# Moving the split of expert weights between VectorE, ScalarE and POOL, with a fourth row buffer and a new order of steps around the expert blocks

**Profiler page.** How to read it: one execution, slowest core, us unless ns; L and a number is a source line. 1 busy time by engine, 2 the same in 40 slices (tenths; PEclk the granted TensorE clock), 3 DMA queues, 4 the chain that set the end, 5 groups by cost and what they waited for, 6 DMA issues and landing times.

```text
span 445.3 us, 5293 instructions; the slowest of 8 cores (432.6 to 445.3 us)
## 1 busy us (share of the span) xinstructions
PE 319.7 (72%) x1686; PEld 269.6 (61%) x1686; DVE 300.4 (67%) x647; ACT 239.7 (54%) x414; POOL 182.7 (41%) x314
## 2 busy tenths in 40 slices
PE   4400016899788779677771098799779799999997
PEld 1100015478566657555650078589679799999995
DVE  1899998476845878757642868653567965775663
ACT  2799992626225757566636554753037554644520
POOL 4477742438204456555404544384034602422300
PEclk9855556599888898998986577589768778999999
DMA  5899400618843987999713471048942019543001
GB/s 139 321 315 291 138 0 11 245 52 305 223 156 69 285 271 256 279 270 302 209 45 109 126 239 46 0 133 195 211 100 36 2 51 334 184 157 128 1 0 47
DMA packets 18651, 69.93 MB, mean 157 GB/s; under 512 B 3914, under 2 KB 4362, under 8 KB 14730
## 3 DMA queue, kind: packets, MB, share of 16 engines
q1 hardware_dynamic: 15984, 52.07, 38.9%
q0 software_dynamic: 2640, 17.53, 13.0%
HBM read 54.35 MB, written 10.49 MB: 146 GB/s over the span
## 4 chain that ended last, share of the span: by engine, by line
PE 47%; DVE 20%; DMA 9%; issue 7%; ACT 6%; SPq 5%; POOL 5%; ACTq 0%; DVEq 0%; POOLq 0%
PE bank L621 15%; PE bank L651 8%; DVE gr_junk L542 7%; DMA bl_rows<-rows_by_expert 5%; SPq L1691 5%; PE bank L1820 3%; POOL unit_lo L268 3%; PE bank L1914 3%; PE bank L945 2%; PE bank L992 2%; DMA unit_raw<-in_moe_w,ro_weights_at 2%; PE bank L1899 2%; POOL unit_raw L883 2%; DVE unit_lo L268 1%; ACT unit_hi L259 1%
## 5 line engine op out<-in xcount | busy, mean ns | idle before, releaser
L268 POOL TENSOR_TENSOR unit_lo<-unit_raw,unit_hi 128x1024 fp32r<-128x1024 f32 x25 | 64.6, 2585 | 120.5 <-ACT unit_hi L259 120.5
L268 DVE TENSOR_TENSOR unit_lo<-unit_raw,unit_hi 128x1024 fp32r<-128x1024 f32 x50 | 87.1, 1753 | 23.7 <-ACT unit_hi L259 18.2
L259 ACT ACTIVATE unit_hi<-unit_raw 128x1024 fp32r<-128x1024 f32 x50 | 50.0, 1052 | 16.0 <-DMA unit_raw<-in_moe_w,ro_weights_at 16.0
L427 PE MATMUL bank<-ident,gr_sim 128*128 128x128 f32 x32 | 6.4, 390 | 47.5 <-DVE gr_sim L564 47.5
L621 PE MATMUL bank<-ml_xT_hi,unit_hi 128*128 128x256 f32 x128 | 36.9, 288 | 0.0
L621 PE MATMUL bank<-ml_xT_hi,unit_lo 128*128 128x256 f32 x128 | 36.8, 288 | 0.0
L621 PE MATMUL bank<-ml_xT_lo,unit_hi 128*128 128x256 f32 x128 | 36.8, 288 | 0.0
L455 ACT ACTIVATE gr_junk<-gr_sim,gr_mid 128x512 bf16<-128x512 f32 x48 | 34.7, 723 | 3.9 <-POOL gr_mid L497 1.2
L427 PEld LDWEIGHTS bank<-ident,gr_sim 128*128 128x128 f32 x32 | 6.2, 302 | 47.7 <-issue 47.7
L263 ACT ACTIVATE unit_hi<-unit_raw 128x1024 fp32r<-128x1024 f32 x25 | 26.3, 1054 | 8.5 <-PE bank L651 8.5
L992 PE MATMUL bank<-unit_hi,bl_hT_hi 128*128 128x512 f32 x30 | 14.5, 483 | 18.8 <-DVE bl_hT_lo L979 18.8
(11 more groups left out here) (334 smaller groups left out, 999.8 us busy)
## 6 DMA issues: line engine op xcount, KB each, us to landing
unit_raw<-in_moe_w SPq DMA_DIRECT2D x10, 1536.0 KB, 8.9
unit_raw<-in_mlp_w SPq DMA_DIRECT2D x8, 1536.0 KB, 8.7
rows_by_expert<-bl_kept SPq DMA_DIRECT2D x1, 3840.0 KB, 26.7
bl_rows<-rows_by_expert SPq DMA_DIRECT2D x15, 256.0 KB, 5.7
outputs_by_expert<-bl_out SPq DMA_DIRECT2D x15, 256.0 KB, 3.6
at_K<-h_hi SPq DMA_DIRECT2D x8, 256.0 KB, 4.6
unit_hi<-in_values POOLq DMA_DIRECT2D x1, 1056.0 KB, 8.8
unit_lo<-in_values POOLq DMA_DIRECT2D x1, 1056.0 KB, 13.0
```

Of the source, the lines that this page charges most:

```text
L259: act.activation(g["w_hi"][buffer_of(u)][:, part], raw[:, part], ACT.Copy).then_inc(ready, 1)
L268: return eng.tensor_tensor(g["w_lo"][buffer_of(u)][:, part], g["raw"][raw_of(u)][:, part], g["w_hi"][buffer_of(u)][:, part].bitcast(F32), ...
```

**Timings so far.**

| | us |
|---|---|
| measured, median of 3 | 446.01 (444.62 to 450.81) |
| profiled execution, its own time | 447.01 |
| its span, slowest core | 445.3 |
| spans of the 8 cores | 432.6 to 445.3 |
| granted TensorE clock of the cores | 0.816 to 0.838 |

**Computes.**

```python
def _L0_ffn_ref(hidden_states, router_w, w_gate, w_up, w_down, sw_gate, sw_up, sw_down):
    E, TOP_K, H = (8, 2, 256)
    x = hidden_states.reshape(-1, d)
    probs = jax.nn.softmax(x @ router_w, axis=-1)
    topk_w, topk_idx = jax.lax.top_k(probs, TOP_K)
    topk_w = topk_w / jnp.sum(topk_w, axis=-1, keepdims=True)
    g = jnp.einsum('td,edh->teh', x, w_gate)
    u = jnp.einsum('td,edh->teh', x, w_up)
    h = jax.nn.silu(g) * u
    y = jnp.einsum('teh,ehd->ted', h, w_down)
    combine = combine.at[jnp.arange(T)[:, None], topk_idx].add(topk_w)
    routed = jnp.einsum('te,ted->td', combine, y)
    shared = (jax.nn.silu(x @ sw_gate) * (x @ sw_up)) @ sw_down
    return routed + shared
...
x = x + jnp.tanh(g_xattn[0]) * _L0_xattn_ref(ctx_512, _layernorm(x), ...)
x = x + jnp.tanh(g_ffn[0]) * _L0_ffn_ref(_layernorm(x), ...)
x = x + jnp.tanh(g_xattn[1]) * _L1_xattn_ref(_layernorm(x), ctx_512, ...)
x = x + jnp.tanh(g_ffn[1]) * _L1_ffn_ref(_layernorm(x), ...)
```

**Change tried.**

- There are four row buffers (the three staged ones and a fourth; the buffers of the normalised tokens are used again).
- In the blocks POOL copies the hi part of down (`Blocks.split_down`), in place of ScalarE, and VectorE makes gate's lo part from unit 2 on, in place of POOL.
- Around the shared expert, the second group of gate and up goes before the first down, and the first two blocks' rows are turned before the second down; ScalarE and VectorE follow that order.
- Two of the four parts of the attention's query and key weights are split in the last blocks; the other two after the blocks, on VectorE after the additions and norm.
- The gathers wait for the units of raw buffer 0 alone (`slot_done`).

```diff
-STAGED = 3
+STAGED = 4
...
+def slot_done(eng, g, p):
+
+    last = max(w for w in range(MLP_FIRST) if raw_of(w) == p)
+    for done in (g["gate_l"], g["up_l"], g["d_l"]):
+        eng.wait_ge(done, last + 1)
...
-        self.staged = [over(f"bl_rows{k}", [P, D], F32, "at_w", at + k * D) for k in range(STAGED)]
-        self.kept = [over(f"bl_kept{t}", [P, D], F32, "at_w", at + (t if t < STAGED else STAGED + 6) * D) for t in range(T)]
-        at += STAGED * D
+        self.kept = [over(f"bl_kept{t}", [P, D], F32, "at_w", at + (0, 1, 2, 9)[t] * D) for t in range(T)]
+        self.staged = self.kept
+        at += 3 * D
...
-        raw_free(pool, self.g, MLP_FIRST)
+        slot_done(pool, self.g, 0)
...
-    def split_down(self, act, u):
-
-        self.y_p.wait(act, u - SHARED - 1)
-        down_hi(act, self.g, u)
+    def split_down(self, pool, u):
+
+        self.y_p.wait(pool, u - SHARED - 1)
+        pool.wait_ge(*raw_arrived(self.g, u))
+        pool.tensor_copy(self.g["w_hi"][buffer_of(u)][:, DOWN], self.g["raw"][raw_of(u)][:, DOWN]).then_inc(self.g["d_h"], 1)
...
     def gpsimd(pool):
...
         blocks.place(pool)
-        gate_lo(pool, g, 2)
-        gate_lo(pool, g, 3)
-        gate_lo(pool, g, 4)
-        for b in range(BLOCKS - 3):
-            u = b + 6
-            if is_extra(u):
-                blocks.load_extra(pool, u)
-            gate_lo(pool, g, b + 5)
+        pool.wait_ge(g["d_h"], 4)
+        for b in range(BLOCKS - 2):
+            if is_extra(b + 6):
+                blocks.load_extra(pool, b + 6)
+            blocks.split_down(pool, b + 4)
...
     def scalar(act):
...
         units.hidden_hi_group(act, 1, 2)
-        units.y_ps.wait(act, T)
-        down_hi(act, g, 2)
         units.silu_group(act, 3)
         units.hidden_hi_group(act, 1, 3)
         gate_up_hi(act, g, 3)
+        units.y_ps.wait(act, T)
+        down_hi(act, g, 2)
+        blocks.rows_hi(act, 0)
+        blocks.rows_hi(act, 1)
         units.y_ps.wait(act, 2 * T)
         down_hi(act, g, 3)
-        blocks.rows_hi(act, 0)
-        blocks.rows_hi(act, 1)
         blocks.silu(act, 0)
...
             blocks.out_ready(act, b)
-            if b + 2 < BLOCKS:
-                blocks.split_down(act, b + 4)
+            if b in (BLOCKS - 3, BLOCKS - 2):
+
+                slot_done(act, g, 2)
+                blocks.turned.wait(act, BLOCKS)
+                att.query_weights_hi(act, b - (BLOCKS - 3))
...
-        for part in range(QK_PARTS):
-            att.query_weights_hi(act, part)
+        att.query_weights_hi(act, 2)
+        att.query_weights_hi(act, 3)
...
     def tensor(pe):
...
         units.gate_up_group(pe, 1, 2)
+        units.gate_up_group(pe, 1, 3)
         routing.places_r.wait(pe, 2)
         units.down(pe, 0)
-        units.gate_up_group(pe, 1, 3)
-        units.down(pe, 1)
 
         units.hid_r.wait(pe, 2 * units.groups)
         blocks.turn_rows(pe, 0)
         blocks.turn_rows(pe, 1)
+        units.down(pe, 1)
         blocks.gate_up(pe, 0)
...
     def vector(dve):
...
+        dve.wait_ge(g["gate_l"], 2)
+        gate_lo(dve, g, 2)
         up_lo(dve, g, 2)
         units.product_group(dve, 2)
         units.hidden_lo_group(dve, 1, 2)
-        units.add(dve, 0)
-        down_lo(dve, g, 2)
         units.product_group(dve, 3)
         units.hidden_lo_group(dve, 1, 3)
+        units.add(dve, 0)
+        gate_lo(dve, g, 3)
         up_lo(dve, g, 3)
+        blocks.rows_lo(dve, 0)
+        blocks.rows_lo(dve, 1)
+        down_lo(dve, g, 2)
         units.add(dve, 1)
         down_lo(dve, g, 3)
-        blocks.rows_lo(dve, 0)
-        blocks.rows_lo(dve, 1)
         blocks.product(dve, 0)
+        gate_lo(dve, g, 4)
         up_lo(dve, g, 4)
         for b in range(BLOCKS):
...
             if b + 3 < BLOCKS:
+                gate_lo(dve, g, b + 5)
                 up_lo(dve, g, b + 5)
+        att.query_weights_lo(dve, 0)
+        att.query_weights_lo(dve, 1)
...
-        for part in range(QK_PARTS - 1):
-            att.query_weights_lo(dve, part)
         add_and_norm(dve, g, weighted, lambda t: (blocks.added.sem, blocks.added.before + TOP_K * (t + 1)), ln_v)
-        att.query_weights_lo(dve, QK_PARTS - 1)
+        att.query_weights_lo(dve, 2)
+        att.query_weights_lo(dve, 3)
```

More of the change, by code:

```diff
@@ L852, in __init__ @@
         self.cleared, self.placed = sem("bl_rows_cleared"), sem("bl_rows_placed")
-        self.staged_in = [was[name] for name in ("x_in", "w_in", "c_in")]
+        self.staged_in = [was[name] for name in ("x_in", "w_in", "c_in", "rt_r")]
         self.stored = [was["g_in"], Signal(sem("bl_out1_stored"))]
```

**After the run.** Faster: a run takes 3.0% less time than it did.

| | before | after |
|---|---|---|
| measured, median | 448.21 us (444.62 to 450.81, 4 runs) | 434.74 us (432.29 to 436.23, 4 runs) |
| ratio after to before, 95% interval | | 0.970 (0.960 to 0.980) |
| span of the profiled slowest core | 445.3 | 434.3 |
| spans of the 8 cores | 432.6 to 445.3 | 420.0 to 434.3 |
| granted TensorE clock of the cores | 0.816 to 0.838 | 0.814 to 0.838 |

A second measurement of the changed kernel, on another chip, gave 430.71 us against 445.02, 0.968 (0.956 to 0.979). The kernel is about 3% faster. Some executions fall into a slower state of the chip, whatever the kernel, and are left out of the times and ratios here.

What follows compares the result with a forecast made beforehand. The prediction took the transfer of weights to set the block loop's pace. It summed -7 us for entrance and loop, then +2 and -3 us at the end, to -8 us: 438 us, range 431 to 445.

Steps and rivals of the forecast that it cites:

- within 2%: Whole kernel: its time changes by no more than 2% either way; chance 0.50.
- five terms of its sum: Ahead of block 0: 4 to 5 us and about 1 us gained; block loop: 1 to 3; after it: +2, -3.
- The entrance: Ahead of block 0: down(1) starts near 116.7 us, block 0 straight after; gains 4 to 5 us, plus about 1 of VectorE chain.
- The loop: Block loop: weight transfers set the pace, engines have slack; looser waits for rows return only 1 to 3 us.
- The division buys almost nothing in itself: Block loop: moving gate's parts to VectorE, down's to POOL trades about 1 us less contention for 1.2 us new work.
- The fourth row buffer: Block loop: loosens two waits for rows of 10.4 and 10.2 us, but busy DMA engines return only 1 to 3 us.
- The end: Last blocks and after: second query part costs 2 us; VectorE's earlier additions gain 3 us, bounded by the eighth gather.
- The other side: POOL's copies stall VectorE 1.2 us in each of 13 blocks, lower clock eats the early gain: 455 us; slower: 0.07.

**Why the prediction was right, and where its loop was not.**

The forecast was 438 us (431 to 445), 8 us less than before. The change took 434.7 against 448.2 us, and 430.7 against 445.0 when measured again: a ratio of 0.97, or 13 to 14 us. Direction and range hold, but the gain was well over the 8 us of the forecast, which gave "within 2%" the larger chance (0.50 against 0.43 for faster). Of the five terms of its sum four came out near their size, and the one for the loop was about three times too small.

**The main cause.** The gain has two parts. One is the entrance, 7.0 us in the trace: gate and up ahead of the first shared down, and the rows turned before the second one, so that the first two blocks' matmuls follow the last shared down at once. With that order put back alone, block 0's output came at 137.7 us in place of 132.6 and the kernel took 0.979 of the time before in place of 0.968 to 0.970. The other is the block loop, 82.8 us from block 0's output to block 12's before and 77.0 (74.5 in a second trace) after. There the DMA engines stood idle less: their busy share from 140 to 200 us went from 0.89 to 0.97 (0.95 in the second trace). It needs two parts of the change together, gate's subtractions on VectorE and a fourth row buffer. With the division of the splits put back alone the kernel took 0.991 and the share was 0.91, with three row buffers 0.980 and 0.89, with both put back 0.990 and 0.89.

**The entrance, forecast 4 to 5 us and 1 of shorter VectorE chain: right.** It was read from the chain of waits, where 3 us of ScalarE and VectorE stood between the last shared down and block 0, and from the DMA engines' idle stretch that waited for block 0's store. It measured 7.0 us, 5.1 of them the order alone and 1.1 VectorE's shorter chain ahead of block 0's hidden rows. One step of it came out only in part: the second shared down was to start at 116.7 us and started at 117.9 (median of the cores). On four cores it was 116.3 to 117.0; the other four had to wait for rows and started it at 119 to 122 us.

**The loop, forecast 1 to 3 us: too small.** This is the step that failed. I took a DMA share of 0.98 and ScalarE's waits of 3 us for its loads as proof that the transfers set the pace of the whole loop, and that the engines' work was slack. But 0.98 was one stretch of 8 us on one core. Over the 60 us of the loop the median core's share was 0.89, and on that one core three waits of 3 us were all that ScalarE waited for loads in it. For a tenth of the time the DMA engines stood idle, and in this program a load waits until the three lo parts of the unit in its buffer are made, so the work of VectorE and POOL was not slack. Most of that tenth was won: 0.97 busy after the change, and 315 in place of 283.5 GB/s, at an unchanged 326 to 327 GB/s per unit of share. As an estimate from these shares, the loop's 82.8 us at 0.97 in place of 0.89 would be 76 us, and 77.0 were measured. The loop gained 5.8 us in the first trace and 8.3 in the second. A part of that may be the granted clock's, which was 0.97 in the loop in place of 0.92; no run holds the clock and changes the rest.

**"The division buys almost nothing in itself": wrong.** Its price was read rightly, 2.55 us of a VectorE subtraction beside POOL's against 1.21 alone, and the mean fell from 2.08 to 1.40 us, so 31 subtractions cost VectorE 42.2 us where 18 had cost 37.5. But the forecast wrote the difference off as slack. With the division put back alone the time rose to 439.5 us, against 432.5 on the same chip for a kernel that kept gate's subtractions on VectorE and had down's copies on ScalarE. The two traces place 4.7 us of this ahead of block 12's output. POOL's copies of down, the other half of that division, bought nothing that could be measured: 0.975 without them, 0.968 and 0.970 with them, intervals that overlap. How the division's gain reaches the end is only partly shown. The chain behind a load is shorter: from ScalarE's first copy of a unit's gate to VectorE's lo part of the hidden rows took 3.6 us in the changed kernel and 4.6 with the division put back (medians in the loop; 5.2 in the kernel before). The earlier issue of the loads is not most of it: with each extra load held back to where POOL stood before, the kernel took 432.1 us against 430.7. Whether it is a smaller part stays open, as that kernel's loop took 77.4 us against 74.5.

**The fourth row buffer, "return only 1 to 3 us": too small as well, in the changed kernel.** Faster blocks bring the transfers closer together, and in the loop the rows' transfer, beside the 1.5 MB loads of weights, took 10.1 us from issue to landing where it took 5.7 (medians; 6.5 and 8.3 in two traces with three buffers). With three buffers PE waited 11.8 us for rows in that loop, with four 1.9, and the loop took 82.2 against 77.0 us. In the kernel before the same wait was only 3.7 us in all. The forecast saw two waits of 10 us for rows in the chain and let the DMA share limit what they return; it did not ask what wait the other gains would create.

**The end, forecast +2 and -3 us: right.** The second query part stands ahead of the last block's hi copy of the hidden rows, which ScalarE began 2.8 us after TensorE had turned them, in place of 0.3. From block 12's output to block 14's it took 12.3 us against 9.1. The way from the last output to the next phase shortened by 2.9 us (17.9 to 15.0), of which 0.7 lie ahead of the last gather's issue and the rest behind it. The two terms come to nothing together, where the forecast had -1 us.

**The other side, 455 us by POOL's copies stalling VectorE and a lower clock: did not come.** A copy takes POOL 1.27 us where the subtraction took 2.77, and VectorE's mean subtraction is 1.40 us beside the copies and 1.22 without them: 0.18 us each, not 1.2 us a block. The granted clock from 120 to 140 us was 0.97, before 0.84 (medians over the cores). The Trainium skill, GPSIMD Engine Reference, section Specifications, says that POOL's SBUF interfaces are shared with VectorE, with contention where VectorE has two SBUF inputs. This case's traces agree, for VectorE's subtractions, which have two inputs, went from 1.22 to 2.57 us beside POOL's subtraction. The Trainium skill, GPSIMD Engine Reference, section Performance versus the Vector engine, puts POOL's two-input operations at about twice a VectorE one; here it is 2.4 against 1.2 us.

**What to carry to other kernels.**

Before a DMA busy share is called the limit of a loop, read it over the whole loop and over all cores: one stretch of 8 us had 0.98 where the loop had 0.89, and the idle tenth was what the loop could gain. Price a buffer in the pipeline as it will be, since a wait of 3.7 us became one of 11.8 once the work around it was faster. Where POOL and VectorE subtract side by side, a 2.4 us operation and one drawn out to 2.6 us do what VectorE alone does in two of 1.2 us, so moving them to VectorE costs it little and frees the hidden rows' lo part about 1 us sooner.

**What the runs showed of the hardware that I had not expected.**

- What POOL's subtraction costs VectorE's beside it. A VectorE subtraction that began at least 0.3 us before the end of POOL's ended 1.08 us after POOL's end, however early it had begun (medians over 165 pairs in the kernel before and 156 in the one with the division put back), so it took anything from 1.6 to 3.4 us. POOL's own was not drawn out: 2.39 us with VectorE idle, 2.41 beside it.
- How far the throughput of stretches of 8 us varies at a nearly full busy share. Where the share was 0.95 or more, the cores moved 258 to 344 GB/s in the kernel before and 299 to 386 in the changed one (140 to 196 us), while over 60 us both moved 326 to 327 GB/s per unit of share.
- Cores of one execution fall into two groups at the entrance of the changed kernel. Its scatter of rows was issued 1 us later on four cores (97.6 to 98.1 against 96.5 to 97.1 us for the first), and those cores issued the staging transfers at 114.0 to 115.0 us in place of 111.5 to 112.3, waited for rows, and began block 0's gate and up at 124.4 to 128.9 us in place of 122.4 to 123.0. A difference of 1 us ahead of a wait grew to 2 to 6 behind it. In the kernel before the first scatter differed as much (96.4 to 98.4 us), but block 0's gate and up only from 127.1 to 129.4.
